# Who makes the sigmoids of a gate integer, who rounds it, and when the up maxima are taken

### What does this kernel compute?

```python
def act_qdq(x):
    qmax = 2.0 ** 15 - 1.0
    scale = jnp.maximum(jnp.max(jnp.abs(x)) / qmax, 1e-12)
    return jnp.clip(jnp.round(x / scale), -qmax - 1.0, qmax) * scale

def fixed_qdq_u16(x):
    scale = 1.0 / 65536.0
    return jnp.clip(jnp.round(x / scale), 0.0, 65535.0) * scale

c = adapter_and_layernorm(x, profile)            # 256 -> 128 -> 256, then norm
c = act_qdq(c)
up = act_qdq(c @ lpbq_dequant(w_up).T)           # 256 -> 768, weights of 4 bits
gate = act_qdq(c @ lpbq_dequant(w_gate).T)
sig = fixed_qdq_u16(jax.nn.sigmoid(gate))
gate = act_qdq(gate * sig)
o = act_qdq(gate * up)
out = x + o @ lpbq_dequant(w_down).T
```

### Which lines change?

GpSimd converts the sigmoids of tiles 2 to 6 to unsigned 16-bit integers, in one buffer of its own, which VectorE's product then reads; VectorE converts those of tiles 0, 1 and 7 as before. The gate tiles 0, 1 and 5 are rounded by VectorE, and 2, 3, 4, 6 and 7 by ScalarE; before, GpSimd rounded 0 and 1 and ScalarE the rest. Tile 7 is handled in two halves, as tile 0 is. VectorE takes fourteen up maxima, not six, before the maximum of the gate products, and the maximum of the last gate tile after tile 0's product. Behind the gate scale ScalarE takes an absolute value before the copy of the same number rather than after it; tiles 1 and 2 are VectorE's, and tile 7's is cut in four, behind the up values 3, 6, 9 and 12. GpSimd rounds all gate products before all up tiles.

```diff
@@ -6,6 +6,7 @@
 P = 128
 F32 = mybir.dt.float32
 I16 = mybir.dt.int16
+U16 = mybir.dt.uint16
 I32 = mybir.dt.int32
 ALU = mybir.AluOpType
 ACT = mybir.ActivationFunctionType
@@ -36,15 +37,17 @@
 
     UPS_BY_TILE = (2, 4, 6, 8, 10, 12, 14, 16)
-    UMAX_BY_TILE = (1, 2, 3, 3, 4, 5, 6, 6)
+    UMAX_BY_TILE = (1, 3, 5, 7, 9, 11, 14, 14)
     SPREAD_H_AT = 18
     UMAX_FROM_PS = NPAIR * T - 2
 
-    POOL_TILES = 2
-    HABS_AFTER_COPY = {0: 17, 1: 18, 3: 20, 4: 21, 5: 22, 6: 22}
-    HABS_AFTER_UABS = {7: 6}
-    HABS_AFTER_UMAX = {2: 19}
-    ABS_ORDER = [*HABS_AFTER_COPY, *HABS_AFTER_UABS]
+    VECTOR_TILES = (0, 1, 5)
+    POOL_TILES = (2, 3, 4, 5, 6)
+    SCALAR_TILES = (2, 3, 4, 6, 7)
+    HABS_AFTER_COPY = {0: 16, 3: 19, 4: 20, 5: 21, 6: 22}
+    LAST_HABS_AFTER = (3, 6, 9, 12)
+    HABS_AFTER_UMAX = {1: 17, 2: 18}
+    ABS_ORDER = [*HABS_AFTER_COPY]
     TOP_AT = 3
     ACT_BLOCKS = 3
 
@@ -145,7 +148,9 @@
 
         gring = [gint[:, :, :].rearrange("p a n -> p (a n)"), gbuf[:, WN:TI].bitcast(I16)]
-        parts = [(0, 0, HALF), (0, HALF, HALF)] + [(t, 0, TI) for t in range(1, T)]
+        parts = [(0, 0, HALF), (0, HALF, HALF)] + [(t, 0, TI) for t in range(1, T - 1)] + [(T - 1, 0, HALF), (T - 1, HALF, HALF)]
+        conv = ubuf[:, KEEP * TE:KEEP * TE + HALF].bitcast(U16)
+        upto = [sum(p[0] <= t for p in parts) for t in range(T)]
         NPART = len(parts)
 
         def gpart(n):
@@ -207,7 +212,7 @@
         gmax_ok, umax_ok = sem("gmax_ok"), sem("umax_ok")
         gtop_ok, top_ok, topi_ok, topsig_ok, neg_ok = (sem(n) for n in ("gtop_ok", "top_ok", "topi_ok", "topsig_ok", "neg_ok"))
         kg_ok, kh_ok, ku_ok = sem("kg_ok"), sem("kh_ok"), sem("ku_ok")
-        gint2_ok = sem("gint2_ok")
+        gint2_ok, sigq2_ok = sem("gint2_ok"), sem("sigq2_ok")
         gint_ok, sig_ok, sigq_ok, h_ok = (sem(n) for n in ("gint_ok", "sig_ok", "sigq_ok", "h_ok"))
         spilled = sem("spilled")
         reload = [sem(f"reload{i}") for i in range(T - KEEP)]
@@ -338,9 +343,11 @@
             quantise_weight(2)
 
-            pool.wait_ge(kg_ok, 1)
-            for n in range(POOL_TILES + 1):
-                pool.tensor_scalar(rpart(n), gpart(n), col(K_G), -1.0, ALU.mult, ALU.mult).then_inc(gint2_ok, 1)
+            pool.wait_ge(pair_ps, NPAIR * (T + 2))
+            for t in POOL_TILES:
+                pool.wait_ge(sig_ok, upto[t])
+                pool.wait_ge(h_ok, upto[t - 1])
+                pool.tensor_scalar(conv, gtile(t), SIG_STEPS, 1.0, ALU.mult, ALU.mult).then_inc(sigq_ok, 1)
 
             def round_h(t):
@@ -366,14 +373,10 @@
                     at_ += n
 
             pool.wait_ge(kh_ok, 1)
-            for t in range(T - 2):
+            for t in range(T):
                 round_h(t)
             pool.wait_ge(ku_ok, 1)
-            round_u(0)
-            round_h(T - 2)
-            round_u(1)
-            round_h(T - 1)
-            for t in range(2, T):
+            for t in range(T):
                 round_u(t)
 
         @block.scalar
@@ -465,16 +468,16 @@
 
             def round_gate(t):
 
-                act.wait_ge(h_ok, t)
-                act.activation(rpart(t + 1), gpart(t + 1), ACT.Copy, scale=col(NK_G)).then_inc(gint_ok, 1)
+                act.wait_ge(h_ok, upto[t - 2])
+                act.activation(gring[t % 2], gtile(t), ACT.Copy, scale=col(NK_G)).then_inc(gint_ok, 1)
 
             def gate_sigmoid(n):
 
                 t = parts[n][0]
-                if t < POOL_TILES:
-                    act.wait_ge(gint2_ok, n + 1)
+                if t in VECTOR_TILES:
+                    act.wait_ge(gint2_ok, sum(p[0] in VECTOR_TILES for p in parts[:n + 1]))
                 else:
-                    act.wait_ge(gint_ok, t - POOL_TILES + 1)
+                    act.wait_ge(gint_ok, SCALAR_TILES.index(t) + 1)
                 if t == T - 1:
                     act.wait_ge(gtop_ok, T)
                 act.activation(gpart(n), rpart(n), ACT.Sigmoid, scale=col(NS_G)).then_inc(sig_ok, 1)
@@ -489,13 +492,13 @@
 
             ups = 0
             act.wait_ge(neg_ok, 2)
-            gate_sigmoid(0)
             for t in range(T):
-                gate_sigmoid(t + 1)
+                for n in range(upto[t - 1] if t else 0, upto[t]):
+                    gate_sigmoid(n)
                 while ups < UPS_BY_TILE[t]:
                     copy_up(ups)
                     ups += 1
-                if POOL_TILES <= t + 1 < T:
+                if t + 1 in SCALAR_TILES:
                     round_gate(t + 1)
                 if t == TOP_AT:
                     act.wait_ge(top_ok, 1)
@@ -504,11 +507,11 @@
                     act.wait_ge(topi_ok, 1)
                     act.activation(top[:, T:T + 1], topi[:, :], ACT.Sigmoid, scale=col(NS_G)).then_inc(topsig_ok, 1)
             while ups < T * NPAIR:
-                copy_up(ups)
-                ups += 1
                 for t, after in HABS_AFTER_COPY.items():
                     if after == ups:
                         abs_h(t)
+                copy_up(ups)
+                ups += 1
 
             act.wait_ge(pair_sb, 3 + 2 * T * NPAIR)
@@ -520,9 +523,12 @@
                 if n >= 2:
                     act.wait_ge(omax_ok, n - 1)
                 act.activation(ua[n % 2].bitcast(I32), half_of(t, half), ACT.Abs, scale=col(K_U)).then_inc(uabs_ok, 1)
-                for i, after in HABS_AFTER_UABS.items():
-                    if after == n + 1:
-                        abs_h(i)
+                if n in LAST_HABS_AFTER:
+                    lo = TI // 4 * LAST_HABS_AFTER.index(n)
+                    act.wait_ge(hq_ok, T - 1)
+                    act.wait_ge(habs_ok, len(ABS_ORDER))
+                    act.activation(habs(T - 1)[:, lo:lo + TI // 4], gtile(T - 1)[:, lo:lo + TI // 4], ACT.Abs, scale=col(K_H))\
+                        .then_inc(habs_ok, 1)
 
             def widen(t, s, cuts=CUTS):
@@ -695,9 +701,14 @@
             dve.wait_ge(kg_ok, 1)
             dve.tensor_scalar(col(NK_G), col(K_G), -1.0, None, ALU.mult).then_inc(neg_ok, 1)
             dve.tensor_scalar(col(NS_G), col(S_G), -1.0, None, ALU.mult).then_inc(neg_ok, 1)
-            take_top(T - 1)
-            dve.wait_ge(gtop_ok, T)
-            dve.reduce_max(top[:, T:T + 1], top[:, 0:T], AX.X).then_inc(top_ok, 1)
+            dve.wait_ge(neg_ok, 1)
+
+            def round_gate(n):
+
+                dve.tensor_scalar(rpart(n), gpart(n), col(NK_G), 1.0, ALU.mult, ALU.mult).then_inc(gint2_ok, 1)
+
+            for n in range(upto[1]):
+                round_gate(n)
 
@@ -716,16 +727,30 @@
 
             def take_h(n):
                 gt = gpart(n)
-                dve.wait_ge(sig_ok, n + 1)
-                dve.tensor_scalar(gt.bitcast(I32), gt, SIG_STEPS, SIG_STEPS - 1.0, ALU.mult, ALU.min).then_inc(sigq_ok, 1)
-                dve.wait_ge(sigq_ok, n + 1)
-                dve.tensor_tensor_reduce(out=gt, in0=gt.bitcast(I32), in1=rpart(n), scale=1.0, scalar=0.0,
+                t = parts[n][0]
+                if t in POOL_TILES:
+                    sigq = conv
+                    dve.wait_ge(sigq_ok, POOL_TILES.index(t) + 1)
+                else:
+                    sigq = gt.bitcast(I32)
+                    dve.wait_ge(sig_ok, n + 1)
+                    dve.tensor_scalar(sigq, gt, SIG_STEPS, SIG_STEPS - 1.0, ALU.mult, ALU.min).then_inc(sigq2_ok, 1)
+                    dve.wait_ge(sigq2_ok, sum(p[0] not in POOL_TILES for p in parts[:n + 1]))
+                dve.tensor_tensor_reduce(out=gt, in0=sigq, in1=rpart(n), scale=1.0, scalar=0.0,
                                          op0=ALU.mult, op1=ALU.max, accum_out=mx2[:, n:n + 1]).then_inc(h_ok, 1)
 
             taken = 0
-            take_h(0)
             for t in range(T):
-                take_h(t + 1)
+                for n in range(upto[t - 1] if t else 0, upto[t]):
+                    take_h(n)
+                if t == 0:
+                    take_top(T - 1)
+                    dve.wait_ge(gtop_ok, T)
+                    dve.reduce_max(top[:, T:T + 1], top[:, 0:T], AX.X).then_inc(top_ok, 1)
+                if 1 < t + 2 < T and t + 2 in VECTOR_TILES:
+                    dve.wait_ge(h_ok, upto[t])
+                    for n in range(upto[t + 1], upto[t + 2]):
+                        round_gate(n)
                 while taken < UMAX_BY_TILE[t]:
                     take_umax(taken)
                     taken += 1
@@ -763,6 +788,8 @@
                     dve.wait_ge(habs_ok, ABS_ORDER.index(t) + 1)
                 if t in HABS_AFTER_UMAX:
                     dve.wait_ge(habs2_ok, list(HABS_AFTER_UMAX).index(t) + 1)
+                if t == T - 1:
+                    dve.wait_ge(habs_ok, len(ABS_ORDER) + 2 * (n % 2) + 2)
                 dve.wait_ge(uabs_ok, n + 1)
                 if n >= 2:
                     dve.wait_ge(omax_ok, n - 1)
```

### Where does the old version spend its time?

The page is one execution under the profiler, slowest core; times in us unless marked ns, Lnnn a source line. Parts: engine busy times, 40 slices in busy tenths (PEclk is TensorE's granted clock), DMA queues, the critical chain, the costliest instruction groups (busy, mean ns, idle before and its releaser), DMA issues. The chain is left out here.

```text
span 377.9 us, 3146 instructions
## 1 busy us (share of the span) xinstructions
PE 321.7 (85%) x958; PEld 167.3 (44%) x958; DVE 273.2 (72%) x325; ACT 197.3 (52%) x180; POOL 100.5 (27%) x62
## 2 busy tenths in 40 slices
PE   7987686899999999999999999940017999999997
PEld 6655463844444444444444334410016444444445
DVE  0397999999996657569996889988798855555111
ACT  2354765613332433419999987888984433333300
POOL 0456635103940000023000006829991000000000
PEclk9898999999999999999999999995555999999999
DMA  5994000000000000000423300053460033333221
GB/s 158 370 330 174 1 0 1 2 2 0 0 0 0 0 0 0 2 1 42 196 95 167 167 0 0 2 203 131 167 254 24 1 111 111 111 111 107 85 87 56
DMA packets 11581, 30.85 MB, mean 82 GB/s; under 512 B 1048, under 2 KB 6960, under 8 KB 10800
## 3 DMA queue, kind: packets, MB, share of 16 engines
q1 hardware_dynamic: 11568, 30.70, 22.3%
HBM read 20.21 MB, written 10.49 MB: 81 GB/s over the span
## 5 line engine op out<-in xcount | busy, mean ns | idle before, releaser
L921 PE MATMUL ps<-ubuf,wuT 128*128 (+1 forms) x192 | 84.0, 594 | 0.9 <-ACT ubuf L464 0.9
L921 PE MATMUL ps<-ubuf,gbuf 128*128 128x512 f32 (+1 forms) x192 | 83.1, 593 | 0.7 <-DVE ubuf L668 0.7
L966 PE MATMUL ps<-ubuf,wdT 128*128 128x512 f32 x168 | 74.0, 603 | 1.0 <-ACT ubuf L532 1.0
L921 PEld LDWEIGHTS ps<-ubuf,wuT 128*128 128x128 f32 x192 | 35.9, 190 | 47.3 <-issue 44.6
L441 ACT ACTIVATE gbuf<-ps 128x1024 f32 (+1 forms) x24 | 24.6, 1023 | 60.8 <-PE ps L921 60.8
L921 PEld LDWEIGHTS ps<-ubuf,gbuf 128*128 128x128 f32 x192 | 36.1, 190 | 44.9 <-issue 44.4
L966 PEld LDWEIGHTS ps<-ubuf,wdT 128*128 128x128 f32 x168 | 32.5, 194 | 41.9 <-issue 41.4
L554 DVE TENSOR_REDUCE mx<-gbuf (+1 forms) x24 | 28.7, 1214 | 20.4 <-ACT gbuf L441 20.4
L822 PE MATMUL ps<-ident 128*128 128x128 f32 x90 | 15.6, 343 | 29.7 <-DVE mx L769 28.0
L351 POOL TENSOR_SCALAR gbuf<-gbuf,sc 128x3072 int16<-128x3072 f32 x8 | 22.6, 2825 | 58.1 <-DVE sc L574 55.8
L791 DVE SCALAR_TENSOR_TENSOR gbuf<-ps,sc,gbuf 128x1024 f32<-128x1024 f32 x7 | 9.0, 1284 | 38.8 <-PE ps L966 38.8
(11 more groups left out here) (94 smaller groups left out, 428.5 us busy)
## 6 DMA issues: line engine op xcount, KB each, us to landing
up_spill<-ubuf SPq DMA_DIRECT2D x4, 1536.0 KB, 5.0
gbuf<-in_x SPq DMA_DIRECT2D x8, 512.0 KB, 6.1
gbuf<-in_x_turned SPq DMA_DIRECT2D x8, 512.0 KB, 3.7
out<-gbuf SPq DMA_DIRECT2D x7, 512.0 KB, 2.9
ubuf<-up_spill SPq DMA_DIRECT2D x2, 1536.0 KB, 7.9
gbuf<-up_spill SPq DMA_DIRECT2D x4, 768.0 KB, 5.4
gbuf<-in_L_cond_down_w SPq DMA_DIRECT2D x8, 128.0 KB, 4.2
gbuf<-in_L_cond_up_w SPq DMA_DIRECT2D x8, 128.0 KB, 4.3
```

The source lines that it names most:

```text
L921: ins = pe.matmul(ps[:, j, :], wT[:, I * c + P * j:I * c + P * (j + 1)], ubuf[:, bass.ds(TE * position + S * c, S)], start=c == 0, stop=c ...
L966: ins = pe.matmul(ps[:, 2 * s + c, :], wdT[:, H * j + P * c:H * j + P * (c + 1)], oq32[s][:, S * j:S * (j + 1)], start=j == 0, stop=j == I ...
```

### How fast was the old version?

| what | value |
| --- | --- |
| median of three runs (lowest to highest) | 380.08 us (378.67 to 381.53) |
| the profiled execution: its time, its span | 379.64 us, 377.9 us |
| busy share: PE, DVE, ACT, POOL | 85%, 72%, 52%, 27% |
| K_G is made (DVE, end of gate products) | 167.5 us |
| last up product on PE ends | 248.9 us |
| first of the 16 product maxima of gate and up starts | 256.77 us |
| down products (PE) start | 290.88 us |
| copy of an up pair (ACT, line 464), mean of 24 | 1,011 ns |

### Did it help?

Run time stayed within half a per cent, up by 0.47%.

The changed kernel takes 382.10 us, median of 13 runs (381.38 to 383.18), and the kernel before, in 13 runs between them, 380.89 us (378.67 to 381.53). The ratio, which is that of the means, is 1.0047, with a 95% interval of 1.0028 to 1.0067: some 1.8 us slower, 1.1 to 2.6 us by the interval; the medians differ by 1.21 us. Two executions in the experiments stood far off in a slow state, one of the kernel before (456.92 us) and one of it with late idle products (2010.44 us): they are in no ratio, though the medians count them. The profiled execution took 381.38 us, with a span of 379.6 us.

A forecast was written before the change was run, and what follows sets the result against it. Gate and up scales are made one after the other, paced by VectorE's maxima and TensorE's 20.77 us of up products. Terms 1.0 + 1.6 - 2.4 - 0.4 = -0.2 us gave 379.9 us, range 376.5 to 383.0.

The forecast's parts named there:

- The gate scale some 1 us later: VectorE's gate stretch: 5.6 us more work, mostly hidden in waits of 1.16 us a tile, delays the gate scale some 1 us.
- TensorE held up 1.6 us by the copy behind an absolute value: ScalarE's seventeenth copy stands behind a 2.85 us absolute value that waits for the gate scale; TensorE stalls about 1.6 us.
- About 2.4 us back, because VectorE's queue of maxima is gone: End of up products: of TensorE's 4.23 us wait for VectorE some 1.2 to 2.4 remain, giving back about 2.4.
- 0.4 us from the last absolute value cut in four: Product maxima: cutting the last absolute value in four may save 0.4 us.
- way to slower, 384 us: Every absolute value before a copy stops TensorE, two more stalls of about 2 us; slower by over 1% had chance 0.14.

### Why was the prediction wrong?

The prediction was a change of -0.2 us, as a sum of four terms between the gate scale and the down products; the kernel became 1.8 us slower (1.1 to 2.6 us). It had the terms right in kind, but one is off in size, and the sum is +0.4 us in the trace. The other 1.4 us are in no term.

- **The gate scale some 1 us later.** Right: 1.20 us. VectorE lost its conversions, but gained three roundings and eight maxima, and waited only 0.68 us in a tile where it had 1.16 us to fill.
- **TensorE held up 1.6 us by the copy behind an absolute value.** Right, though in the profiled execution something else filled that time: the up products took 22.48 us in place of 20.77, which is 1.71 us, at a granted clock of 0.50 after TensorE had stood idle for 3.49 us waiting for the gate maximum. In a trace of the changed kernel with idle products later on, the clock stayed at 1.00 behind that wait; there TensorE waited 1.44 us for the copy, and the up products took 22.47 us all the same.
- **About 2.4 us back, because VectorE's queue of maxima is gone.** This is the step that failed. Of the 4.23 us from the last up product to the spread, 2.41 remained, so 1.82 came back. The prediction took the last maxima to follow TensorE. They follow a ScalarE copy: VectorE waits 2.44 us for it, and three maxima come behind it. From the gate maximum to the up maximum the forecast was 0.8 us less (1.6 and -2.4); measured were 25.20 us in place of 25.31, 0.1 us less.
- **0.4 us from the last absolute value cut in four.** Right: from the first product maximum to the last it is 0.38 us shorter. Before, VectorE waited once for 2.44 us there; now four times for 0.52 us.
- The spread itself took 0.49 us in place of 0.79, which no term had. With it the sum of what was measured is 1.20 + 1.71 - 1.82 - 0.30 - 0.38 = +0.41 us, the +0.40 of the traces but for rounding.

The prediction's way to slower, 384 us, was that each absolute value ahead of a copy stops TensorE in turn. It came true in part: the copies were held back one after the other, but the up products of the profiled execution ran without a break. VectorE's maxima stood in TensorE's place.

The main cause of the loss in the changed stretch is the new order on ScalarE behind the gate scale. An absolute value stands ahead of five of the last eight copies of up pairs, four of them one copy sooner than before, and each waits for K_H or for a GpSimd rounding of 2.8 us. So ScalarE idles 7.90 us with two pairs to copy, then 3.21 us more, and the chain rounding, absolute value, copy, maximum takes the place of the queue of maxima that the change removed. With the copies put ahead again and nothing else changed, both with TensorE kept at work on idle products in its waits, the time fell from 377.57 to 375.87 us, and the up maximum was read 0.88 us sooner behind the gate maximum. By the means the fall is 1.5 us (0.4 to 2.6 us); the traces show 1.09 us between the same two points, from K_G's maximum to the last product maximum (122.41 and 121.32 us). In the kernel before with the same idle products these are 121.81 us, so that in the traces the rest of the change pays 0.49 us; the times, 375.87 against 376.51 us, are too close to show it. The fourteen maxima ahead of the gate maximum are not the cause: with six again the kernel took 383.96 us, 1.0082 times the kernel before beside it, where the changed kernel has 1.0047.

Open is why the times differ by more than the traces. From K_G's maximum to the last product maximum the changed kernel lost 0.40 us in the profiled execution, and 0.42 to 0.73 us in the three pairs of traces in which both kernels had the same idle products added. That is less than the interval's lower end of 1.1 us. With TensorE kept at work in its early and late waits the two kernels differed by 1.06 us, 377.57 against 376.51 (in the traces by 0.60 us between the two maxima and by 0.39 us ahead of K_G's); without it, by 1.2 us in the medians. The early part moves from run to run: K_G's maximum was read at 165.2 to 168.1 us in eight traces whose instructions up to there are the same but for the idle products, and it went with where TensorE's half-clock stretches lay, in either kernel. The first 16 us left out, with one at 31 to 37 us and none behind it the reading came at 165.2 to 165.4 us (the kernel before twice, the changed kernel with its spread one pair later); with two, at 41 to 46 and 68 to 73 us, at 167.1 to 168.1 us (the kernel before with late idle products, the changed kernel with them and with six maxima). The two others (33 to 37 and 67 to 71 us; 42 to 46 us alone) have 166.8 and 166.7 us. Whether the change makes the dearer places more frequent, or the runs happened to, was not settled; holding the late clock alone left a difference of 1.25 us, so the down products are not the place.

On the clock, the Trainium skill's page "TensorE: Matmul & The Clock Gate" says, in "What's actually happening", that the half rate is the default, that activity releases it, and that the moment of the change is not tied to a kernel's start and so varies from run to run. The traces agree: in the profiled execution of the changed kernel the granted clock from 67 to 80 us was 0.87, in that of the kernel before 1.00, and the same transpositions and products took about 1.4 us longer.

### What carries over to other kernels?

When a queue is taken off the end of a stage, follow the next chain to the same event before counting the gain: here it ran over ScalarE's order, and only 1.82 us of the 2.4 came back. An engine that works in order should not have an instruction that needs a scale not yet known ahead of copies that other engines wait for. Where TensorE must wait for a maximum, look whether a half clock behind the wait ends last: it cost nothing while the copies were held back (22.48 us with it, 22.47 without), and with the copies ahead the up products, still 22.46 us, ended last. And compare variants from a common event inside the trace, since what lies ahead of it moved by up to 2.9 us from trace to trace.

### What did the runs show of the hardware?

VectorE and GpSimd held each other up in places. The rounding of tile 5 on VectorE and a conversion on GpSimd in the changed kernel (timelines of the two engines):

```profile
200.75 1.82 DVE L708 TENSOR_SCALAR gbuf<-gbuf,sc 128x3072 int16<-128x3072 f32 x1
```

```profile
201.75 3.42 POOL L350 TENSOR_SCALAR ubuf<-gbuf 128x3072 uint16<-128x3072 f32 x1 [4.44 <-ACT gbuf L483]
208.99 2.75 POOL L350 TENSOR_SCALAR ubuf<-gbuf 128x3072 uint16<-128x3072 f32 x1 [3.81 <-DVE mx L739]
```

The conversion that starts during the rounding takes 3.42 us, the other four 2.75 each. In the kernel before, VectorE's first conversion of half a tile took 3.09 us beside GpSimd's rounding, and 0.95 us without it. The Trainium skill's page "SBUF — State Buffer" says in "Who interferes with whom" that the two engines share a pair of ports which one holds for a whole instruction, that `tensor_scalar` on VectorE can need it, and that `tensor_reduce` does not on this chip. The traces agree: an up maximum took 1.22 us while GpSimd rounded (at 235.77 us) and 1.21 us while it stood idle (at 181.79 us).

One wait did not always lower TensorE's clock: behind 3.5 us of waiting for the gate maximum the granted clock was 0.50 for some 3 us in four traces of the changed kernel and its variants, and stayed at 1.00 in a fifth.

Keeping TensorE at work on idle products through its waits took 3.1 us off the kernel before (379.57 to 376.51 us on the same chip) and, by the ratios 1.0047 and 0.9951, about 3.6 us off the changed one: more than the whole difference that was studied.
